# Softmax row sums divided out behind the mixing instead of ahead of it

## What was changed

The exponentials are transposed and mixed unscaled. GpSimd takes the reciprocals of a head's eight sums per partition at once; VectorE transposes them, they are stored to DRAM in the order of the rows and loaded again as one row of 1024 broadcast to 64 partitions, and GpSimd multiplies each pair of heads' mixed values by it, after adding the odd half. The first tile's exponentials have one buffer, and its transpose moves ahead of the slot of the second's. ScalarE copies the mixed values out of PSUM in four pieces instead of two, the bank that the projection reuses first, and splits the projection's input a slot later. The bias matmul is gone; GpSimd adds the bias and clips at zero. The cuts of the mixing, (0, 8, 16), are those of before.

```diff
+    CUTS = (0, 8, 16)
+    PIECES = 4
...
+            def store_inv(b, u):
+                until(sp, inv_turned, b, UNITS, u + 1)
...
+                until(sp, att_kept, b, PAIRS, u // 2 - PAIRS + 1)
...
+                for i in range(KB):
+                    sp.dma_start(inv_row(b, u)[:, :, i, :].rearrange("o c r -> (o c) r"),
+                                 inv_t[i * BLK:i * BLK + QT, :]).then_inc(inv_out, 16)
+            def load_inv(b, u):
+                until(sp, inv_out, b, UNITS * KB * 16, (u + 1) * KB * 16)
...
+                until(sp, att_kept, b, PAIRS, u // 2)
...
+                sp.dma_start(inv_b[u % 2 * HD:(u % 2 + 1) * HD, :],
+                             inv_row(b, u).rearrange("o c i r -> o (c i r)").to_broadcast([HD, N])).then_inc(inv_in, 16)
...
-                u, e = (t + 2) // T, (t + 2) % T
+                u, e = t // T, t % T
                 if e < 2 and there(b, u, UNITS) and not (b is FIRST and u < 1):
                     load_v(b, u, (2 * e, 2 * e + 1))
+                u = (t - 5) // T
+                if (t - 5) % T == 0 and there(b, u, UNITS):
+                    store_inv(b, u)
+                u = (t - 6) // T
+                if (t - 6) % T == 0 and there(b, u, UNITS):
+                    load_inv(b, u)
...
+            def invert(b, u):
+                until(pool, exped, b, TILES, 2 * T * (u + 1))
+                until(pool, inv_turned, b, UNITS, u)
+                nc.gpsimd.tensor_tensor(row_inv[:, 0:QT], row_sum[:, u % 2, :], neg_one[:, :], ALU.pow
...
-            def normalise(b, t):
...
-                nc.gpsimd.tensor_scalar(part, part, row_inv[:, t % RING, 0:1], 1.0, ALU.mult, ALU.mult
...
+            def combine(b, par, g):
                 part = att[:, par ^ (g // PAIRS & 1), g % PAIRS, :]
+                until(pool, halves_kept, b, PIECES * UNITS, 2 * PIECES * (g + 1))
+                nc.gpsimd.tensor_tensor(part, part, att_odd[:, :], ALU.add).then_inc(odd_added, 1)
+                until(pool, odd_added, b, PAIRS, g + 1)
+                until(pool, inv_in, b, UNITS * 16, (g + 1) * 32)
+                nc.gpsimd.tensor_tensor(part, part, inv_b[:, :], ALU.mult).then_inc(att_kept, 1)
...
             def add_x(b, o):
                 zo = z[:, o % Z_RING, :]
+                until(pool, copied_out, b, QT, o + 1)
...
+                nc.gpsimd.tensor_tensor(zo, zo, bias[:, :], ALU.add).then_inc(biased, 1)
...
+                nc.gpsimd.tensor_scalar(zo, zo, 0.0, 0.0, ALU.max, ALU.add).then_inc(clipped, 1)
...
             def slot(b, par, t):
-                if there(b, t + 1, STEPS):
-                    invert(b, t + 1)
-                    normalise(b, t + 1)
+                if t % T == T - 1 and there(b, t // T, UNITS):
+                    invert(b, t // T)
                 g = t // (2 * T) - 1
-                if t % (2 * T) == 2 and there(b, g, PAIRS):
-                    add_odd(b, par, g)
-                for o in outs_of(b, t, -2):
+                if t % (2 * T) == T + 1 and there(b, g, PAIRS):
+                    combine(b, par, g)
+                for o in outs_of(b, t, -1):
                     split_low(b, par, o)
...
-                nc.tensor.matmul(outp, ones[:, :], bias_pad[:, :], start=True, stop=False)
...
-            def normalise(b, t):
...
+            def keep(b, par, u, odd, first):
...
+                i = slice(0, 1) if first else slice(1, KB)
+                to = odd_part(u % HEADS) if odd else att_part(par ^ (u // UNITS & 1), u % HEADS)
+                nc.scalar.activation(to[:, i], mixed_part(odd, i), ACT.Copy).then_inc(halves_kept, 1)
...
-                nc.scalar.activation(z[:, o % Z_RING, :], outp, ACT.Relu).then_inc(clipped, 1)
+                nc.scalar.activation(z[:, o % Z_RING, :], outp, ACT.Copy).then_inc(copied_out, 1)
...
-                if t % T == 2 and there(b, u, UNITS):
-                    keep_halves(b, par, u)
+                keeping = t % T == CHUNKS and there(b, u, UNITS)
+                if keeping:
+                    keep(b, par, u, 0, True)
+                    keep(b, par, u, 1, True)
                 for o in outs_of(b, t, 1):
-                    clip(b, o)
+                    copy_out(b, o)
                 if there(b, t + 1, STEPS):
                     exponential(b, t + 1, 1)
-                for o in outs_of(b, t, -2):
+                if keeping:
+                    keep(b, par, u, 0, False)
+                    keep(b, par, u, 1, False)
+                for o in outs_of(b, t, -1):
                     split_high(b, par, o)
-                if there(b, t + 1, STEPS):
-                    normalise(b, t + 1)
...
-                until(dve, turned, b, TILES, 2 * (t - RING) + e + 1)
+                until(dve, turned, b, TILES, 2 * (t - RING) + 2 if e else 2 * (t - 1) + 1)
...
+            def turn_inv(b, u):
+                until(dve, inverted, b, UNITS, u + 1)
+                until(dve, inv_out, b, UNITS * KB * 16, u * KB * 16)
+                nc.vector.transpose(inv_t[:, :], row_inv[:, :]).then_inc(inv_turned, 1)
...
-                for e in range(2):
-                    if t >= 0 and there(b, t, STEPS):
-                        turn(b, t, e)
+                if t >= 0 and there(b, t, STEPS):
+                    turn(b, t, 1)
+                if there(b, t + 1, STEPS):
+                    turn(b, t + 1, 0)
+                u = t // T - 1
+                if t % T == 0 and there(b, u, UNITS):
+                    turn_inv(b, u)
```

More of the change, by code:

```diff
@@ L305, in _, with attend @@
             batch(ROUNDS - 1, 1, last=True)
-def attend(nc, x, adj, wo, bo, qk_all, v_all, out):
+def attend(nc, x, adj, wo, bo, qk_all, v_all, inv_all, out):
     FIRST, LAST = 0, BATCH - 1
@@ L322, in attend @@
     PAIRED = FJ // 2
-    CHUNKS = 2
-    CW = PAIRED // CHUNKS
+    CUTS = (0, 8, 16)
+    CHUNKS = len(CUTS) - 1
+    PIECES = 4
     AHEAD = 2
@@ L370, in attend @@
         wo_lo = sb("wo_lo", [P, PAIRS, D], F32R)
-        bias_pad = sb("bias_pad", [P, D], F32R)
-        ones = sb("ones", [P, P], F32R)
+        bias = sb("bias", [P, D], F32)
         q_part = sb("q_part", [P, 2, 2, T * P], F32R)
@@ L377, in attend @@
         mask = sb("mask", [P, 2, QT, N], U8)
-        prob = sb("prob", [P, RING, 2, N], F32)
+        prob_first = sb("prob_first", [P, N], F32)
+        prob_second = sb("prob_second", [P, RING, N], F32)
         neg_max = sb("neg_max", [P, RING, 2], F32)
-        row_sum = sb("row_sum", [P, RING, 2], F32)
-        row_inv = sb("row_inv", [P, RING, 2], F32)
-        neg_one = sb("neg_one", [P, 2], F32)
+        row_sum = sb("row_sum", [P, 2, QT], F32)
+        row_inv = sb("row_inv", [P, BLK], F32)
+        inv_t = sb("inv_t", [P, BLK], F32)
+        inv_b = sb("inv_b", [P, N], F32)
+        neg_one = sb("neg_one", [P, QT], F32)
         prob_t = sb("prob_t", [P, 2, FJ, 2, T, BLK], F32)
@@ L396, in attend @@
         wo_raw = att[:, 0, 0:2, :].rearrange("p a (g n) -> p (a g) n", g=2)
-        bias_raw = att[:, 0, 2, 0:D]
         adj_first = prob_t[:, 1, :, :, :, :].rearrange("p j e t r -> p (j e t r)").bitcast(I32)
@@ L420, in attend @@
         inverted = sem("inverted")
-        normed = [sem("normed_first"), sem("normed_second")]
+        inv_turned = sem("inv_turned")
+        inv_out = sem("inv_out")
+        inv_in = sem("inv_in")
+        odd_added = sem("odd_added")
         turned = sem("turned")
@@ L428, in attend @@
         projected = sem("projected")
+        copied_out = sem("copied_out")
+        biased = sem("biased")
         clipped = sem("clipped")
@@ L441, in rows_of, with prob @@
             return t[one(b), q * P:(q + 1) * P, :].rearrange("o p n -> p (o n)")
+        def prob(t, e):
+            return prob_second[:, t % RING, :] if e else prob_first[:, :]
         def att_part(par, h):
@@ L448, in odd_part, with mixed_part @@
             return att_odd[h % 2 * HD:(h % 2 + 1) * HD, :].rearrange("p (t i r) -> p i t r", t=QT, i=KB)
-        def mixed_part(odd):
-            return mixed[odd * HD:(odd + 1) * HD, :, 0:QT * BLK].rearrange("p i (t r) -> p i t r", t=QT)
+        def mixed_part(odd, i):
+            return mixed[odd * HD:(odd + 1) * HD, i, 0:QT * BLK].rearrange("p i (t r) -> p i t r", t=QT)
         def att_tile(par, o):
@@ L477, in load_v, with inv_row @@
                                  ).then_inc(v_in[u % 2], 16)
+            def inv_row(b, u):
+                return inv_all[u % HEADS:u % HEADS + 1, :, :, :]
+            def store_inv(b, u):
+                until(sp, inv_turned, b, UNITS, u + 1)
+                sp.nop(nofuse=True)
+                until(sp, att_kept, b, PAIRS, u // 2 - PAIRS + 1)
+                sp.nop(nofuse=True)
+                for i in range(KB):
[3 more added lines that the diff above has]
+                until(sp, inv_out, b, UNITS * KB * 16, (u + 1) * KB * 16)
+                sp.nop(nofuse=True)
+                until(sp, att_kept, b, PAIRS, u // 2)
+                sp.nop(nofuse=True)
```

(101 more changed lines are left out.)

10 lines of the change are left out of this document (removed).

## The program it belongs to

```python
x = (16, 1024, 512) float32; adj = (16, 1024, 1024) int32; 8 heads of 64
q, k, v = x @ Wq + bq, x @ Wk + bk, x @ Wv + bv
logits = q @ k.T / sqrt(64)
logits = where(adj > 0, logits, -1e9)
out = softmax(logits) @ v                     # per head, then joined to (1024, 512)
y = x + relu(out @ Wo + bo)
return (y - mean(y)) / sqrt(var(y) + 1e-5)    # over the 512
```

## Where the time went without the edit

| | |
|---|---|
| profiled execution | 4092.45 us (span 4090.7 us) |
| TensorE busy | 3519.6 us (86%) |
| VectorE busy | 2854.2 us (70%) |
| ScalarE busy | 2411.9 us (59%) |
| GpSimd busy | 1880.8 us (46%) |
| masking and maximum (L755) | 1024 of 1220 ns |
| transpose (L765) | 1024 of 1223 ns |
| scaling on ScalarE (L686) / GpSimd (L554) | 512 of 1154 ns / 512 of 1127 ns |
| reciprocal (L546) | 512 of 704 ns |
| bytes moved | 683.33 MB, 167 GB/s over the span |

### Profiler output for the unedited kernel

The page is one execution under the profiler, slowest core; times in us unless marked ns, Lnnn a source line. Parts: engine busy times, 40 slices in busy tenths (PEclk is TensorE's granted clock), DMA queues, the critical chain, the costliest instruction groups (busy, mean ns, idle before and its releaser), DMA issues.

```text
span 4090.7 us, 115459 instructions
## 1 busy us (share of the span) xinstructions
PE 3519.6 (86%) x45184; PEld 2617.1 (64%) x45184; DVE 2854.2 (70%) x3757; ACT 2411.9 (59%) x3368; POOL 1880.8 (46%) x2104
## 2 busy tenths in 40 slices
PE   8999999999757888888887888888788888888885
PEld 6888888888645556665665666566566656666654
DVE  3333333333278898888888888788788888889991
ACT  2222222222166777776777777677677777777782
POOL 0000000000034666666666666666666666667665
PEclk9999999999878998888888888888888888889898
DMA  6565656565575776766676767676667666777661
GB/s 209 185 192 184 200 175 200 175 200 176 174 160 130 171 174 161 175 163 158 162 173 147 177 161 171 149 176 163 158 164 175 161 161 161 174 167 170 156 142 54
DMA packets 367025, 683.33 MB, mean 167 GB/s; under 512 B 167552, under 2 KB 167552, under 8 KB 333696
## 3 DMA queue, kind: packets, MB, share of 16 engines
q1 hardware_dynamic: 366464, 675.95, 65.0%
HBM read 474.48 MB, written 201.33 MB: 165 GB/s over the span
## 4 chain that ended last, share of the span: by engine, by line
PE 33%; issue 16%; DVE 12%; POOL 9%; ACT 2%; DMA 1%; DVEq 0%; POOLq 0%; SPq 0%; ACTq 0%
PE score L624 14%; PE mixed L640 10%; PE mixed L655 8%; DVE prob L755 5%; DVE prob_t L765 5%; POOL row_inv L546 2%; PE mixed L652 2%; DVE stats L772 1%; POOL prob L554 1%; POOL z L573 1%; ACT prob L680 1%; POOL att L561 1%; POOL att_lo L565 1%; POOL mask L539 1%; DMA prob_t<-in_adj_dram 1%
## 5 line engine op out<-in xcount | busy, mean ns | idle before, releaser
L624 PE MATMUL score<-k_part,q_part 64*128 64x512 f32 x6144 | 997.1, 464 | 511.2 <-DVE neg_max L755 488.9
L755 DVE CUSTOM_DVE_ANT_0 prob<-score,mask 128x1024 f32<-128x1024 f32 x1024 | 1210.8, 1220 | 258.1 <-PE score L624 195.9
L765 DVE STREAM_TRANSPOSE prob_t<-prob 128x1024 f32<-128x1024 f32 x1024 | 1212.7, 1223 | 130.1 <-POOL prob L554 129.9
L680 ACT ACTIVATE prob<-prob,neg_max 128x1024 f32<-128x1024 f32 x1024 | 1165.9, 1139 | 81.2 <-DVE neg_max L755 79.6
L624 PEld LDWEIGHTS score<-k_part,q_part 64*128 64x128 f32 x6144 | 625.1, 214 | 829.0 <-DVE neg_max L755 557.0
L640 PE MATMUL mixed<-prob_t,v_block 32*64 32x256 f32 x32768 | 961.6, 381 | 2.5 <-DVE prob_t L765 2.5
L686 ACT ACTIVATE prob<-prob,row_inv 128x1024 f32<-128x1024 f32 x512 | 590.6, 1154 | 503.0 <-POOL row_inv L546 503.0
L640 PEld LDWEIGHTS mixed<-prob_t,v_block 32*64 32x64 f32 x32768 | 736.5, 133 | 208.1 <-issue 104.7
L546 POOL TENSOR_TENSOR row_inv<-row_sum,neg_one 128x2 f32<-128x2 f32 x512 | 360.4, 704 | 891.7 <-ACT prob L680 891.7
L224 ACT ACTIVATE out_qk<-bank,bias_qk 128x512 fp32r<-128x512 f32 x256 | 176.2, 689 | 807.8 <-PE bank L184 794.7
L554 POOL TENSOR_SCALAR prob<-prob,row_inv 128x1024 f32<-128x1024 f32 x512 | 577.1, 1127 | 90.2 <-POOL row_inv L546 90.2
(11 more groups left out here) (47 smaller groups left out, 3250.9 us busy)
## 6 DMA issues: line engine op xcount, KB each, us to landing
qk_all<-out_qk SPq DMA_DIRECT2D x256, 512.0 KB, 2.8
k_part<-qk_all SPq DMA_DIRECT2D x256, 512.0 KB, 7.9
v_block<-v_all SPq DMA_DIRECT2D x512, 256.0 KB, 6.8
q_part<-qk_all SPq DMA_DIRECT2D x256, 256.0 KB, 6.1
adj_in<-in_adj_dram SPq DMA_DIRECT2D x120, 512.0 KB, 6.8
x_raw<-in_x_t_dram SPq DMA_DIRECT2D x32, 1024.0 KB, 7.2
v_all<-out_v SPq DMA_DIRECT2D x512, 64.0 KB, 1.7
x_res<-in_x_dram SPq DMA_DIRECT2D x128, 256.0 KB, 7.4
```

The costliest lines, as they stand in the source:

```text
L624: last = nc.tensor.matmul(score[e][:, cols], q_part[rows, u % 2, a, s * P:(s + 1) * P], k_part[rows, u % 2, c, cols], start=n == 0, stop=n ...
L680: nc.scalar.activation(part, part, ACT.Exp, bias=neg_max[:, t % RING, e:e + 1], scale=-1.0, accum_out=row_sum[:, t % RING, e:e + 1]).then_ ...
L755: nc.vector.tensor_tensor_reduce(out=prob[:, t % RING, e, :], in0=score[e][:, :], in1=mask[:, par ^ (t // STEPS), t % T + T * e, :], scale ...
L765: nc.vector.transpose(prob_t[:, u % 2, :, e, t % T, :], prob[:, t % RING, e, :].rearrange("p (j c) -> p j c", j=FJ)).then_inc(turned, 1)
```

## A guess before measuring

It took TensorE to pace three of a head's four steps and VectorE the third; 4087 less 45 for the bias matmul plus 17 at the end is near 4058. It predicted 4057 us, range 4028 to 4082.

## Timing with the edit

The kernel now needs 1.0% less time.

The changed kernel takes 4043.97 us (median of 4 runs, 4037.38 to 4049.16) against 4085.68 (4083.92 to 4089.41): a ratio of 0.9896, 95% interval 0.9879 to 0.9913. The profiled execution has a span of 4047.1 us; before 4090.7.

The account below looks back on a forecast made before the run.

Parts of the forecast that it names:

- Next to nothing: In the heads: ending VectorE's 82.4 us wait for normalised rows (in 2,200 us) gains almost nothing, as TensorE is last there.
- the fourth step: Last of a head's four steps (about 22 us together): paced by TensorE, whose next scores start only behind the projection.
- the clock its drop behind that: In the heads: TensorE's clock still drops behind its pause, since masks, maxima and transposes stay as many; no separate size.
- What leaves the path is the bias matmul, 34 to 55 us: At the projection in the heads: dropping this matmul saves 0.27 to 0.43 us each, over 127 projections.
- The end: After the heads, without overlap: GpSimd's bias and clip cost about 2.3 us less 0.4 per tile, about 17 us.
- The way to the other side that I named: In the heads: ScalarE's four-piece keeping and later split delay transposes or projection 0.5 us each, 64 us; about 4122, slower 0.11.

## Review

### Why the prediction was right, and its two terms wrong

The prediction was a small gain: 4087 us, less 45 in the heads for the bias matmul that is gone, plus 17 at the end for the bias and the clip on GpSimd. That sum is 4059 us (it was written as 4058 and put down as 4057), with a range of 4028 to 4082. The time is 4044. The direction and the range held, in part by luck: both terms were too small (88.7 and 45.5 us in the profiled executions), so that their errors offset each other, and the first was put on the wrong cause.

**The main cause.** The gain comes from taking the scaling by the rows' sums, and VectorE's wait for it, from between exponential and transpose. With that alone taken out of the kernel before, which leaves the softmax's division out, and the bias matmul left in, the time fell from 4090.1 to 3967.4 us (ratio 0.9697). No run took the wait out and left the scaling in; that the wait is what counts is read from the heads below. The rest of the change gives back 76.6 us of the 122.7 (each ratio is to the runs of the kernel before beside it):

| step, from the kernel before | us | ratio to before |
|---|---|---|
| scaling and its wait out | 3967.4 | 0.9697 |
| and the new order, four pieces, one buffer, later load of v | 3984.6 | 0.9741 |
| and the sums transposed, stored, loaded, multiplied | 4005.3 | 0.9784 |
| and the bias and the clipping on GpSimd: the change | 4044.0 | 0.9896 |

The two middle steps, 17 and 21 us, are rough: the intervals of their ratios lie side by side (0.9681 to 0.9713, 0.9719 to 0.9763, 0.9762 to 0.9806).

**"Next to nothing" of VectorE's wait for scaled rows, because TensorE is last in the fourth step: this step failed.** The wait was 0.84 us a head (82.4 us in 98 waits). In the head looked at, TensorE's scores took 2.82 us at the lower clock and were done at 2414.84 (us from the start); VectorE's transposes, late by 0.90, ended at 2415.23. So at the next mask VectorE was last by a little, while at the next scores, 2418.35, TensorE was, as forecast (the masks were done at 2417.5): the two were near level. In a head whose scores stay at the lower clock (2.5 us or more) the gain is indeed small, 22.09 to 21.68 us in the mean. But while VectorE waited, a higher clock could not shorten the step: from the first mask of step 0 to that of step 1 it took 5.69 us in the 9 heads before whose scores took under 1.8 us, 1.02 of it VectorE's wait, and 5.60 in those at the lower clock. With the wait gone it takes 4.58 us where the scores take under 1.8 us, and more heads do: 39 of the 118 with a projection instead of 9. Such heads take 19.98 us in the mean. Heads under 20.6 us, apart from the first batch and the five behind a jump of the loop, went from none of 114 to 35, and the mean of these 114 from 22.01 to 21.10 us. I had read the lower clock as fixed ("the clock its drop behind that"), from one timeline. That the earlier start of the scores is what lets more of them run at the higher clock is inferred; the counts are what is shown. The first batch, in which heads 0 to 7 have no projection beside them, shows the wait without any of this: 195.2 to 181.1 us, at a mean granted clock of 0.78 in both.

**"What leaves the path is the bias matmul, 34 to 55 us": this step failed too.** With the matmul put back into the changed kernel, the heads took 2787.9 us, without it 2791.6. A head whose scores were at the lower clock did get shorter without it, from 21.90 to 21.67 us in the mean, a little less than the 0.27 to 0.43 forecast (and 118 projections, not 127, begin within the heads). But fewer heads had their scores at the higher clock (under 1.8 us): 11 of 118 without the matmul, 25 with it, and that took the gain back. The clearer pair is another: the kernel before without scaling and with its bias on GpSimd took 4046.9 us; a matmul of the same size added to each projection, GpSimd's work left as it was, brought it to 3997.2, the granted clock from 1500 to 3700 us from 0.89 to 0.92, and the heads from 2801.9 to 2747.3 us. The heads with scores under 1.8 us went from 2 to 42 of 118; those at 2.5 us or more stayed as long, 21.63 and 21.67 us. TensorE granted 1.2 GHz for longer cost more than the matmul. The Trainium skill, "TensorE: Matmul & The Clock Gate", section "What's actually happening", has the lower clock as the default and activity as what releases it; by that rule less work in a step can lower the clock, and this pair of runs agrees, with 0.89 and 0.92.

**The end: mechanism right, size off.** GpSimd's bias and clip do stand ahead of the split that the next projection needs. I took the clip for 0.77 us, as the last scaling of the same 512 columns; it took 1.94. One projection followed another after 11.9 us instead of 8.3, where I had reckoned with 1.9 us more. The move of the bias to GpSimd cost 31.9 us of the end (142.0, and 110.1 with the bias back on TensorE). The other 13.6 are the rest of the change, which the sum had left out: the last batch's first projection started 26.8 us behind the last mask before, 41.5 in the changed kernel and still 38.5 with the bias back. Some 4 us are the multiplication of the last pair behind another tile's output in GpSimd's queue (the end is 137.6 us with it ahead, in one run). With the bias back and the sums' way out the end was 104.5 us, without the new order and pieces as well 94.6.

**The way to the other side that I named** was that ScalarE's four pieces hold up VectorE or the projection by 0.5 us a head. The new order, pieces, buffer and load of v together cost 17.2 us in all, but 0.30 us in a usual head (21.10 to 21.40), 34 us over 114 of them; the five heads behind a jump of the loop gave 32 back. Which of the four it is was not tried. Moving the bias was the greater risk: alone, with GpSimd still scaling, it made the kernel 420 us slower (4510.6), since VectorE's wait for scaled rows went from 82.4 to 338.3 us in the same stretch.

Left open: why the new order and pieces lengthen the usual head while the five heads behind a jump of the loop get shorter (125.7 us for 157.7), and what the way of the sums costs where. One profile of each is all there is, and single runs of one kernel differ by up to 19 us.

### What to carry to other kernels

A wait that sits in a step where two engines are level can be worth more than its place on the path of one timeline says: look at the same step in many heads, and at both clocks. Price a matmul that is taken away by what it does to the granted clock as well, and count how often the next matmuls run at either level. Before work is moved to an engine, look at who waits for that engine's queue, and at the stretches with no overlap, where each microsecond counts in full.

### What the runs showed of the hardware

- One matmul of 512 columns more per projection made a kernel 50 us faster (4046.9 to 3997.2) at the same pause of 2.97 us ahead of the scores; the granted clock went from 0.89 to 0.92, and the scores behind the pause ran at the higher clock in 42 of 118 heads instead of 2.
- GpSimd's tensor_scalar of 128x512 takes 1.94 us as maximum and addition with two constants, 0.77 us as addition and multiplication with a value per partition. The Trainium skill, "GPSIMD Engine Reference", section 3.1, gives 769 ns for 512 elements in the best case; the scaling agrees, with 0.77 us, and the clip took two and a half times as long.
- GpSimd's power took 0.70 us for two columns and 1.67 for eight.
- The first head behind a jump back of the loop over batches is the longer one: in the kernel before 158.1 us for five such heads, 22.0 for a usual one; with the new order and without the sums' way 125.7 and 21.4. How much of it is the jump's own is not shown.
